# Turning queries and probabilities in 32x32 blocks on VectorE with a regrouping trip through DRAM

## The diff under test

The TensorE transposes of queries and probabilities go. VectorE turns 32x32 blocks in place of them: the queries straight from PSUM into `q_b`, the probabilities from `sx` into `p_b`. The blocks are put in order by DMA through two DRAM tensors. Queries are written in pieces of 128 bytes by four DMAs a step and read back by one DMA in pieces of 512 bytes; probabilities are written by one DMA in rows of 2 KB and read back by four DMAs in pieces of 512 bytes. ScalarE loses two copies of queries and takes over the multiplication by 1/sum, in four instructions; the high part of the probabilities is now copied from SBUF. Queries are made three steps ahead instead of two, and the values are multiplied two steps behind instead of one. Weight loads and splits are placed anew in the same loops, and the first steps of the expert stage are interleaved anew with the last attention steps.

```diff
+            def q_out(t):
+                n = t % 2
+                sp.wait_ge(s.q_blocked, t + 1)
+                after(sp, s.q_in_dma[n], 16 * (t // 2))
+                blocks = q_dram[n].rearrange("h (j c) (i r) -> i c (h j) r", j=NB, i=NB)
+                for i in range(NB):
+                    sp.dma_start(blocks[i], q_b[NR * i:NR * i + NR, n, :].rearrange("p (n r) -> p n r", r=NR)
+                                 ).then_inc(s.q_out_dma[n], 16)
+            def q_in(t):
+                n = t % 2
+                sp.wait_ge(s.q_out_dma[n], 16 * NB * (t // 2 + 1))
+                after(sp, s.s_done, t - 1)
+                sp.dma_start(q_t[:, n], q_dram[n].rearrange("h p t -> p h t")).then_inc(s.q_in_dma[n], 16)
+            def p_out(t):
+                n = t % 2
+                sp.wait_ge(s.p_blocked, t + 1)
+                after(sp, s.p_in_dma[n], 16 * NB * (t // 2))
+                sp.dma_start(p_dram[n], p_b[:]).then_inc(s.p_out_dma[n], 16)
+            def p_in(t):
+                n = t % 2
+                sp.wait_ge(s.p_out_dma[n], 16 * (t // 2 + 1))
+                after(sp, s.p_lo_done, t - 1)
+                blocks = p_dram[n].rearrange("(i c) (j f) -> j c i f", i=NB, j=NB)
+                for j in range(NB):
+                    sp.dma_start(pt[NR * j:NR * j + NR, n].rearrange("p (i f) -> p i f", i=NB),
+                                 blocks[j]).then_inc(s.p_in_dma[n], 16)
...
+            for i in range(NT):                       # SyncE
+                p_out(i)
+                if i + 3 < NT:
+                    q_out(i + 3)
+                p_in(i)
+                if i + 3 < NT:
+                    q_in(i + 3)
...
-            def copy_q(t):
-                copy(q_n[:, t % 2], pb[Q_BANKS[t % 2]][:]).then_inc(s.q_copied, 1)
-            def save_q(t):
-                copy(q_t[:, t % 2], pb[5][:]).then_inc(s.q_saved, 1)
+            def normalise(t):                         # ScalarE
+                act.wait_ge(s.s_rsum, t + 1)
+                for h in range(R):
+                    ins = act.activation(sx[:, h, :], sx[:, h, :], ACT.Copy, scale=rsum[:, h:h + 1])
+                ins.then_inc(s.p_normed, 1)
             def save_p(t):
-                act.wait_ge(s.p_turned, t + 1)
+                act.wait_ge(s.p_in_dma[t % 2], 16 * NB * (t // 2 + 1))
                 after(act, s.pv_done, t)
-                copy(pt_hi[:], pb[1][:]).then_inc(s.p_hi_done, 1)
+                copy(pt_hi[:], pt[:, t % 2, :]).then_inc(s.p_hi_done, 1)
...
             for i in range(NT):                       # ScalarE
                 if i >= 2:
                     save_attention(i - 2)
                 exps(i)
-                if i >= 1:
+                normalise(i)
+                if 1 <= i < LAST:
                     save_p(i - 1)
-                if i + 1 < NT:
-                    save_q(i + 1)
-                if i + 2 < NT:
-                    copy_q(i + 2)
-                    square_q(i + 2)
+                if i + 3 < NT:
+                    square_q(i + 3)
...
+            def block_q(t):                           # VectorE
+                dve.wait_ge(s.q_done, t + 1)
+                after(dve, s.q_out_dma[t % 2], 16 * NB * (t // 2))
+                dve.transpose(out=q_b[:, t % 2, :], in_=pb[Q_BANKS[t % 2]][:]).then_inc(s.q_blocked, 1)
...
-                dve.tensor_tensor(pr[:], sx[:], rsum[:].unsqueeze(2).to_broadcast([P, R, P]), ALU.mult).then_inc(s.p_done, 1)
+            def block_probs(t):
+                dve.wait_ge(s.p_normed, t + 1)
+                after(dve, s.p_out_dma[(t - 1) % 2], 16 * ((t + 1) // 2))
+                dve.transpose(out=p_b[:].rearrange("p (j h r) -> p h j r", j=NB, h=R),
+                              in_=sx[:].rearrange("p h (j c) -> p h j c", j=NB)).then_inc(s.p_blocked, 1)
...
             for i in range(NT):                       # VectorE
                 if i + 1 < NT:
                     mean_q(i + 1)
+                scores(i)
                 if i >= 2:
                     attention_rest(i - 2)
-                scores(i)
-                normalise(i)
-                if i >= 1:
+                row_recip(i)
+                if i + 3 < NT:
+                    block_q(i + 3)
+                block_probs(i)
+                if 1 <= i < LAST:
                     p_rest(i - 1)
                 if i >= 2:
                     add_o(i - 2)
...
             for i in range(NT):                       # TensorE
                 scores(i)
-                if i + 2 < NT:
-                    queries(i + 2)
-                if i >= 1:
-                    turn_p(i - 1)
-                if i + 1 < NT:
-                    turn_q(i + 1)
+                if i >= 2:
+                    attend(i - 2)
+                if i + 3 < NT:
+                    queries(i + 3)
                 if i >= 2:
                     project_out(i - 2)
-                if i >= 1:
-                    attend(i - 1)
```

More of the change, by code:

```diff
@@ L42 @@
 RING = 6
+NR = 32
+NB = P // NR
 SELF_SCALE = float(P) ** -0.5
@@ L102, in __init__ @@
         self.q_done = sem("q_done")
-        self.q_copied = sem("q_copied")
+        self.q_blocked = sem("q_blocked")
         self.q_squared = sem("q_squared")
@@ L106, in __init__ @@
         self.q_rsqrt = sem("q_rsqrt")
-        self.q_turned = sem("q_turned")
-        self.q_saved = sem("q_saved")
         self.s_done = sem("s_done")
@@ L113, in __init__ @@
         self.s_rsum = sem("s_rsum")
-        self.p_done = sem("p_done")
-        self.p_turned = sem("p_turned")
+        self.p_normed = sem("p_normed")
+        self.p_blocked = sem("p_blocked")
         self.p_hi_done = sem("p_hi_done")
@@ L152, in __init__ @@
         self.x_dma = [sem(f"x_dma{i}") for i in range(2)]
+        self.q_out_dma = [sem(f"q_out_dma{i}") for i in range(2)]
+        self.q_in_dma = [sem(f"q_in_dma{i}") for i in range(2)]
+        self.p_out_dma = [sem(f"p_out_dma{i}") for i in range(2)]
+        self.p_in_dma = [sem(f"p_in_dma{i}") for i in range(2)]
 def after(eng, sem, value):
@@ L161, in build @@
 def build(nc, x_nat, x_cols, x_rows, ctx_t, mask, wq_t, wkv_t, wo_t, qn_w, kn_w,
-          gate_wt, gate_last, gate_bias, w1, b1_t, w2, b2, out):
+          gate_wt, gate_last, gate_bias, w1, b1_t, w2, b2, out, q_dram, p_dram):
     with ExitStack() as stack:
@@ L255, in build @@
         sx = sb("sx", [P, R, P])
-        pr = sb("pr", [P, R, P])
-        pt_hi = sb("pt_hi", [P, R, P], F32R)
-        pt_lo = sb("pt_lo", [P, R, P], F32R)
+        p_b = sb("p_b", [P, R * P])
+        pt_hi = sb("pt_hi", [P, R * P], F32R)
+        pt_lo = sb("pt_lo", [P, R * P], F32R)
         at_hi = sb("at_hi", [P, R, P], F32R)
         at_lo = sb("at_lo", [P, R, P], F32R)
+        pt = sb("pt", [P, 2, R * P])
         assert cur[0] <= at_k_only
@@ L266, in build @@
         wo_lo_a = sb("wo_lo_a", [P, 4, D], F32R)
-        q_n = sb("q_n", [P, 2, R, P])
+        q_b = sb("q_b", [P, 2, R * P])
         q_t = sb("q_t", [P, 2, R, P])
@@ L304, in build @@
         hid = sb("hid", [P, 2, HALF_T])
-        cur[0] = at["q_n"]
+        cur[0] = at["q_b"]
         gate_b = sb("gate_b", [P, E, D])
@@ L423, in load_ff @@
                     sp.dma_start(raw[:, n % 4, :], (w1, w2)[w][e, k * P:(k + 1) * P, :]).then_inc(s.ff_dma[n % 4], 16)
-            load_ff(0, 4)
+            load_wq(0)
+            load_wq(1)
+            load_wo(0)
+            load_wo(1)
+            for m in range(2, 6):
+                load_wq(m)
+            q_out(0)
+            q_in(0)
+            load_wo(2)
+            q_out(1)
+            q_in(1)
+            load_wo(3)
+            q_out(2)
+            q_in(2)
+            for i in range(NT):
+                g, j = i // B, i % B
+                p_out(i)
[4 more added lines that the diff above has]
+                    q_in(i + 3)
+                if j == 0 and g < G - 1:
+                    load_wq(4 * g + 6)
+                if j == 1 and g < G - 1:
+                    load_wq(4 * g + 7)
+                if j == 2 and g < G - 1:
+                    load_wo(4 * g + 4)
+                if j == 3 and g < G - 1:
+                    load_wo(4 * g + 5)
+                if j == 4 and g < G - 2:
+                    load_wq(4 * g + 8)
+                if j == 5 and g < G - 2:
+                    load_wq(4 * g + 9)
+                if j == 6 and g < G - 1:
+                    load_wo(4 * g + 6)
+                if j == 7 and g < G - 1:
+                    load_wo(4 * g + 7)
+                if i == NT - 6:
+                    sp.wait_ge(s.wq_lo_done, 4 * G)
+                    sp.wait_ge(s.wo_lo_done, 4 * G)
+                    load_ff(0, 4)
+                if i == NT - 2:
+                    load_ff(4, 6)
             sp.wait_ge(s.s_done, NT)
@@ L428, in _ @@
                 sp.dma_start(gate_b[:, e, :], gate_wt[e:e + 1, :].to_broadcast([P, D])).then_inc(s.gate_dma, 16)
-            load_ff(4, 24)
+            load_ff(6, 24)
```

(112 more changed lines are left out.)

## The computation

```
x = layernorm(x + self_attention(x))            # x + x + message, over the batch, per column
q = rmsnorm(x @ Wq.T)      # 32 heads of 128
k = rmsnorm(ctx @ Wk.T)    # 8 heads of 128, each serving 4 query heads
v = ctx @ Wv.T
p = softmax(q @ k.T / sqrt(128) + mask)         # per batch and head, 128 x 128
x = layernorm(x + concat(p @ v) @ Wo.T)
gate = softmax([x, ratio] @ gate_w + gate_b)    # top 2 of 3 experts, per batch
x = layernorm(x + sum over the chosen experts of weight * (act_e(x @ W1 + b1) @ W2 + b2))
```

## The kernel as it stood

| what | value |
|---|---|
| time, median of 3 (range) | 819.28 us (818.27 to 819.97) |
| profiled execution: time, span | 819.46 us, 817.7 us |
| granted TensorE clock, mean | 0.982 |
| busy: PE, weight loads, DVE, ACT, POOL | 95%, 80%, 61%, 50%, 45% |
| PE busy in the stretch 200 to 600 us | 100.00 of each 100 us |
| DMA there, mean share of 16 engines | 0.09 to 0.11, at 26 to 38 GB/s |
| L729 ACT exponentials, 128x128, mean | 390 ns, sum read-out 187 ns beside each |
| L717 ACT squares, 128x128, mean | 284 ns, sum read-out 217 ns beside each |
| L986 DVE x + projection, 128x512, mean | 687 ns |
| L977 DVE probabilities x 1/sum, 128x512, mean | 766 ns |
| L613 ACT copies of 128x512 out of PSUM | 575 to 600 ns |
| L392 SPq, issue of one 256 KB load | 327 to 432 ns |

### Profiler output for the unedited kernel

How to read it: one execution, slowest core, us unless ns; L and a number is a source line. 1 busy time by engine, 2 the same in 40 slices (tenths; PEclk the granted TensorE clock), 3 DMA queues, 4 the chain that set the end, 5 groups by cost and what they waited for, 6 DMA issues and landing times. The chain is left out here.

```text
span 817.7 us, 12326 instructions
## 1 busy us (share of the span) xinstructions
PE 778.1 (95%) x4006; PEld 656.2 (80%) x4006; DVE 497.2 (61%) x1078; ACT 409.5 (50%) x1563; POOL 367.5 (45%) x331
## 2 busy tenths in 40 slices
PE   6999999999999999999999999999999789499997
PEld 5788787888888888888888888888887668378885
DVE  6675431555656556565565666565567659994636
ACT  4465234565565656656565565656555533122221
POOL 5443425353644544635635536446234569900101
PEclk9999999999999999999999999999999989799999
DMA  9532001100100101001001011010010312200101
GB/s 304 178 128 78 14 14 52 40 26 27 53 27 26 50 4 53 26 27 51 27 26 53 13 41 53 1 52 27 1 52 1 117 52 87 80 1 1 52 0 52
DMA packets 23455, 40.19 MB, mean 49 GB/s; under 512 B 3040, under 2 KB 5216, under 8 KB 23392
## 3 DMA queue, kind: packets, MB, share of 16 engines
q1 hardware_dynamic: 23392, 39.41, 15.0%
HBM read 37.30 MB, written 2.10 MB: 48 GB/s over the span
## 5 line engine op out<-in xcount | busy, mean ns | idle before, releaser
L729 ACT ACTIVATE sx<-sx,neg_max 128x128 f32<-128x128 f32 x256 | 99.7, 390 | 164.2 <-DVE neg_max L970 164.2
L461 POOL TENSOR_TENSOR q_rstd<-q_ms,neghalf 128x4 f32<-128x4 f32 x64 | 64.6, 1009 | 229.0 <-DVE q_ms L956 228.9
L974 DVE RECIPROCAL rsum<-esum 128x4 f32<-128x4 f32 x64 | 11.4, 178 | 107.7 <-ACT sx L729 107.7
L986 DVE TENSOR_TENSOR x<-x,bank 128x512 f32<-128x512 f32 x64 | 44.0, 687 | 50.5 <-PE bank L1342 50.5
L1310 PEld LDWEIGHTS bank<-k_t,q_t 128*128 128x128 f32 x512 | 67.8, 193 | 7.2 <-ACT q_t L613 2.2
L1291 PE MATMUL bank<-wq_hi_a,x_hi 128*128 128x512 f32 x176 | 72.4, 412 | 0.0
L1340 PE MATMUL bank<-wo_hi_a,at_hi 128*128 128x512 f32 x176 | 72.4, 412 | 0.0
L965 DVE SCALAR_TENSOR_TENSOR sx<-bank,q_rstd,mask_sb 128x128 f32<-128x128 f32 x256 | 71.5, 342 | 0.0
L461 POOL TENSOR_TENSOR rstd<-ve,neghalf 128x1 f32<-128x1 f32 (+1 forms) x18 | 11.8, 654 | 132.5 <-DVE ve L925 126.8
L1310 PE MATMUL bank<-k_t,q_t 128*128 128x128 f32 x512 | 68.6, 278 | 1.9 <-ACT q_t L613 1.9
L1293 PE MATMUL bank<-wq_hi_a,x_lo 128*128 128x512 f32 x176 | 69.3, 394 | 0.0
(11 more groups left out here) (182 smaller groups left out, 2166.4 us busy)
## 6 DMA issues: line engine op xcount, KB each, us to landing
raw<-wq_t SPq DMA_DIRECT2D x32, 256.0 KB, 2.9
raw<-wo_t SPq DMA_DIRECT2D x32, 256.0 KB, 2.8
raw<-w SPq DMA_DIRECT2D x24, 256.0 KB, 2.7
cols<-x_cols SPq DMA_DIRECT2D x8, 256.0 KB, 3.0
ctx_raw<-ctx_t SPq DMA_DIRECT2D x8, 256.0 KB, 4.4
wk_raw<-wkv_t SPq DMA_DIRECT2D x8, 256.0 KB, 5.3
rows<-x_rows SPq DMA_DIRECT2D x8, 256.0 KB, 2.8
x<-x_nat SPq DMA_DIRECT2D x2, 1024.0 KB, 9.0
```

Source lines behind the costliest of these rows:

```text
L461: return pool.tensor_tensor(dst, src, neghalf[:, 0:n], ALU.pow)
L729: ins = act.activation(sx[:, h, :], sx[:, h, :], ACT.Exp, bias=neg_max[:, h:h + 1], accum_out=esum[:, h:h + 1])
```

## On the chip

Faster: a run takes 3.0% less time than it did.

The changed kernel takes 794.3 us (median of 4 runs, 791.68 to 796.04) against 818.77 us before: ratio 0.9699, 95% interval 0.9666 to 0.9733, so 24.5 us faster where 19 us slower was forecast.

The account below looks back on a forecast made before the run. The prediction took the probabilities' DRAM trip to bound the loop: 8.7 us plus 7.7 more over two steps, 8.2 a step against 7.92. Over 64 steps that is 19 us slower: 838 us, range 782 to 905.

Parts of the forecast that it names:

- the softmax ring: VectorE and ScalarE taking turns on one tile in each step of the 64-step loop; put at about 7.1 us.
- TensorE's share: TensorE's step without its eight transposes (0.79 us): 7.13 us instead of 7.92, worth 50 us if nothing else binds.
- the trip of the probabilities: Probabilities stored to DRAM and loaded back, with query stores issued between: 7.0 us unhindered, 8.7 with queueing.
- the four ScalarE multiplications: Term of the softmax step on ScalarE, after the reciprocal; estimated at 1.0 us from the squares' 284 ns.
- the block turn: VectorE's block turn of the probabilities in the softmax step, estimated like any 128x512 pass at 0.68 us.
- the other terms: Rest of the softmax sum: masking to reciprocal 3.56 us, reciprocal 0.2, low part 0.68, addition 0.69, small things 0.2.
- queueing: Delay on the DMA queues from 1 MB a step, mostly small pieces; estimated at 1.5 to 2 us.
- four query stores: SyncE's issues between the store and the loads of the probabilities; about 2 us, at 0.43 each.
- The last load: Last of four loads bringing the probabilities back from DRAM; given 2.9 us to land.
- The way to the other side: Strongest case for faster: small pieces pass without queueing, 38 us come off, 781 us; chance of faster 0.36.

## Afterwards

### Why the prediction was wrong

**The cause of the measured outcome.** TensorE set the step before, at 7.93 us without idle time, and 0.79 us of it were transposes. Without them its matmuls add up to 7.03 us, and the step falls until the next ring holds it, the softmax that VectorE and ScalarE hand back and forth: 6.96 us undisturbed, 7.30 in the mean. With eight idle transposes a step put back on TensorE and everything else left as changed, every steady step took 7.95 us and the kernel 828.7 us instead of 794.3: 34 us hang on the turns alone. That the softmax ring holds the step now is read from the waits: VectorE waited for TensorE's projection in every step before, and between 200 and 500 us of the changed kernel in none. No run shortened that ring.

**TensorE's share: right in kind, 0.1 us too long.** A step of 7.13 us and 50 us of possible gain were forecast for TensorE alone. Its parts add up to 7.03 us, as the projection behind the transposes also lost 0.1 us (2.82 us before, 2.72 after). With the trip of the probabilities through DRAM left out the steady step did measure 7.13 us, but that is a coincidence: the chain of waits there does not pass through TensorE.

**The softmax ring: nearly right in sum.** It was put at about 7.1 us, though its terms add up to 7.0, and measured 6.96 in steps that wait for nothing. Inside it the four ScalarE multiplications took 1.28 us, not 1.0, and the block turn 0.71, not 0.68; the other terms came out smaller. Left out was that the low part of the probabilities runs beside GpSimd's splits of weights: without the trip it took 0.80 us in the mean and 0.65 in the median, which is most of the way from 6.96 to 7.13.

**The trip of the probabilities: this step failed.** It was put at 7.0 us unhindered and 8.7 with 1.5 to 2 us of queueing in every step, and with 7.7 us from there to the block turn two steps on it was to set a step of 8.2. (Two slips in the sum are small: four query stores at 0.43 us are 1.7 and not 2, and took 2.07 in an unhindered step; 8.2 lies 0.28 above 7.92.) The loop does close that way, but the trip is shorter and most steps do not hang on it. From the end of the block turn to the last landing it took 6.0 to 7.9 us between 200 and 500 us, 6.6 in the mean. In undisturbed steps it has about 6.3 us before ScalarE's copy waits: one that took 6.25 delayed nothing. Two terms were too big. The last load was given 2.9 us to land, the time of a 256 KB load, but it moves 64 KB and landed in 2.0, which alone makes 6.1 of the 7.0. And the queueing was charged to every step: though the DMA engines were busy at 0.71, only 12 of 41 steps waited for the trip, for up to 1.6 us. With the trip left out the kernel took 782.7 us, so the trip costs 12 us, 9 of them in the steady steps (0.17 us each), where about 1.1 us a step (8.2 against 7.1) had been charged. The way to the other side that the prediction named, both rings near 7.3 and 781 us, came closer: the mean steady step is 7.30, though as a mix of steps of 6.96 and longer ones, and the ends of the loop keep the time above 781.

**What makes it late at times** is settled in part. One store of queries a step instead of four took the kernel to 785.1 us, the same bytes in rows of 2 KB to 788.8 us; both let the loads follow the store sooner, so the part of the issues and the part of the small pieces are not told apart. In the latest of the trips between 200 and 500 us (7.92 us from the block turn to the copy) the loads waited for the store's own landing, 4.5 us after its issue, and not for the four stores of queries ahead of them.

**The ends of the loop were left out of the sum.** Up to step 4 the changed kernel loses 4.9 us and in the last six steps 3.9. The last come mostly from the trip, which nothing covers there: without it they take 52.5 us instead of 55.7. The start is a matter of order on SyncE. The timeline of the changed kernel at step 1:

```profile
141.15 0.50 SPq L397 DMA_DIRECT2D raw<-wo_t  x1
...
144.36 1.04 POOL L525 TENSOR_TENSOR wo_hi_a<-raw,ones 128x512 fp32r<-128x512 f32 x1 [5.83 <-DMA raw<-wo_t]
...
149.07 1.01 POOL L518 TENSOR_TENSOR q_rstd<-q_ms,neghalf 128x4 f32<-128x4 f32 x1
...
150.22 1.13 DVE L1031 SCALAR_TENSOR_TENSOR sx<-bank,q_rstd,mask_sb 128x128 f32<-128x128 f32 x4 [3.41 <-POOL q_rstd L518]
```

A weight load issued behind the first query trips holds GpSimd for 5.83 us; the splits then stand ahead of the reciprocal root of the queries, which VectorE waits 3.41 us for, and TensorE behind it. No run moved that load, so this is read from the trace alone.

### What to carry to other kernels

When one engine is busy without a gap, work taken off it is worth its time on that engine until the next ring's length; write out every ring, and charge waiting only where it exceeds the slack of that ring. Price a DMA by one of its own size, and a round trip by the wait it leaves at its consumer, not by the busy share of the DMA engines. Add the fill and the drain: a latency that the steady loop hides is paid in full at both ends.

### What the runs showed of the hardware

The small pieces were cheap. Between 200 and 500 us of the kernel before, the engines were busy at 0.11 and moved 34 GB/s, nearly all in 2 KB rows: 0.11 x 16 x 300 = 528 us for about 5,000 rows, 0.106 us each. A changed step keeps them busy for 0.71 x 16 x 7.30 = 83 us, one with 2 KB rows of queries for 0.60 x 16 x 7.25 = 70 us. The 2048 pieces so cost 13 us more than 128 rows (13.6 us), an estimate of 13 ns a piece of 128 bytes: an eighth of a row's time for a sixteenth of its bytes. The packets of 128 bytes in the changed kernel's trace take 13.5 ns in the mean. The page "DMA: Bandwidth & Descriptors" of the Trainium skill (Specifications) wants 512 bytes or more for full rate; these runs agree in direction, at about half the rate, and the kernel had room for it.

VectorE's low part of the probabilities, whose two inputs now both lie in SBUF, took 0.65 us alone and 1.40 us beside a GpSimd split; with one input in PSUM, before, it took 0.674 to 0.685 us between 300 and 560 us. In the run without the trip, 200 to 500 us, all 26 low parts with no split beside them took 0.65 us, and the 16 that began beside one 0.75 to 1.41: about 0.55 us more than the split still had to run. Before, 10 of 38 ran beside a split and took 0.68 us like the others. The page "SBUF — State Buffer" of the Trainium skill (SBUF: two separate sides) calls the port pair of VectorE and GpSimd an exclusive lock, which a VectorE instruction with two SBUF inputs needs against a GpSimd instruction that reads SBUF, as the splits do; the trace agrees.
